# Seeding four banks before a rounding, an opening taken column half by column half, and the order of two side jobs

### What is the reference?

```python
# features (512, 2, 5128), W_ft (512, 5128), stm (512, 2, 1): here 1024 rows of features
w = jnp.einsum('bpf,mf->bpm', features, W_ft) + b_ft
accumulator = stm * w
l1_x = jnp.clip(accumulator, 0.0, 1.0).reshape(features.shape[0], -1)
l2_x = jnp.clip(l1_x @ W1.T + b1, 0.0, 1.0)
return l2_x @ W2.T + b2
```

### What was edited?

In the opening, the first half of the first X column half (columns 0 to 255) is rounded by ScalarE and columns 256 to 511 by VectorE; the A half of step 1 is rounded in two pieces; and in halves that are split, TensorE does all six products of column half 0 and then all six of column half 1. Before the fourth pass, ScalarE drains banks 0 to 3 and seeds them ahead of the rounding of step 61, and drains banks 4 to 7 behind it. The rest's W rows are rounded, lowered and copied before its X rows.

```diff
 def pieces(g, pos):
-    if (g, pos) == (0, 0) or (g < STAGED and pos == 1):
+    if pos == 0 and g < 2 or pos == 1 and g < STAGED:
         return (0, BANK), (BANK, COLS)
...
 # ScalarE, open_half
             for i, (a, b) in enumerate(pieces(g, 0)):
-                if i:
+                if g == 0 and i == 1:
                     sc.wait_ge(open_x_loaded[STAGED], 16)
+                if g == 0 and i == 0:
+                    b = SHARE                                  # 256
                 nc.scalar.activation(x_hi[:, g % HI, 0, a:b], open_x[:, g, a:b], ACT.Copy).then_inc(open_hi, 1)
...
-    def drain(f):
-        for b in range(8):
+    def drain(f, banks=range(8)):
+        for b in banks:
...
-                if 1 <= b <= 4:
-                    seed(b - 1)
+                if 2 <= b <= 3:
+                    seed(b - 2)
+                if b == 3:
+                    seed(2)
+                    seed(3)
...
     for g in range(OPEN, STEPS):
+        if g == 14:
+            sc.wait_ge(rest_signed, 1)
+            nc.scalar.activation(wr[:, :, :], wr_raw[:, :, :], ACT.Copy).then_inc(rest_hi, 1)
         if g == 15:
             sc.wait_ge(rest_loaded, 16 * 2)
             nc.scalar.activation(xr[:, :, :], xr_raw[:, :, :], ACT.Copy).then_inc(rest_hi, 1)
-            sc.wait_ge(rest_signed, 1)
-            nc.scalar.activation(wr[:, :, :], wr_raw[:, :, :], ACT.Copy).then_inc(rest_hi, 1)
...
+        if g == 3 * K_PAIRS + 1:
+            drain(2, range(4))
         if g == 3 * K_PAIRS + 2:
-            drain(2)
+            drain(2, range(4, 8))
         round_step(g)
...
 # VectorE, ahead of the opening (w_lo of half (0, 0) and TensorE wait for share_hi)
+    dve.wait_ge(open_x_loaded[0], 16)
+    nc.vector.tensor_copy(x_hi[:, 0, 0, SHARE:BANK], open_x[:, 0, SHARE:BANK]).then_inc(share_hi, 1)
...
 # VectorE, behind low_step(g): wr_low moves from g == 17 to g == 14, xr_low stays at g == 15
...
 # TensorE, open_products
-    for c in range(PERSP):
-        if split or c == 0:
-            pe.wait_ge(open_hi, before + 2 + c)
+    groups = ((0,), (1,)) if split else ((0, 1),)
+    for i, cs in enumerate(groups):
+        pe.wait_ge(open_hi, before + 2 + i)
+        for c in cs:
+            for m in range(2):
+                product(bank + m * 2 + c, wh, xh, m, c, g == 0)
+        pe.wait_ge(open_lo, before + 1)
         for m in range(2):
-            product(bank + m * 2 + c, wh, xh, m, c, g == 0)
-    pe.wait_ge(open_lo, before + 1)
-    for m in range(2):
-        for c in range(PERSP):
-            product(bank + m * 2 + c, wl, xh, m, c, False)
-    for c in range(PERSP):
-        if split or c == 0:
-            pe.wait_ge(open_lo, before + 2 + c)
-        for m in range(2):
-            mm = product(bank + m * 2 + c, wh, xl, m, c, False)
+            for c in cs:
+                product(bank + m * 2 + c, wl, xh, m, c, False)
+        pe.wait_ge(open_lo, before + 2 + i)
+        for c in cs:
+            for m in range(2):
+                mm = product(bank + m * 2 + c, wh, xl, m, c, False)
```

More of the change, by code:

```diff
@@ L28 @@
 BANK = 512
+SHARE = 256
 WARM_UP = 22
@@ L133, in feature_net @@
         open_lo = sem("open_lo")
+        share_hi = sem("share_hi")
         a_done = sem("a_done")
@@ L308, in _ @@
             pool.wait_ge(rest_low, 1)
+            for q in range(2 * R, P, 4 * R):
+                pool.dma_start(wr[q:q + 2 * R, :, :].bitcast(F32), wr_low[q:q + 2 * R, :, :].bitcast(F32))\
+                    .then_inc(rest_ready, 16)
+            pool.wait_ge(rest_low, 2)
             for q in range(R, P, 2 * R):
                 pool.dma_start(xr[q:q + R, :, :].bitcast(F32), xr_low[q:q + R, :, :].bitcast(F32))\
[L311 to L314, removed]
                     .then_inc(rest_ready, 16)
@@ L429, in open_low @@
                                         ALU.subtract).then_inc(open_lo, 1)
+                if (g, pos) == (0, 0):
+                    dve.wait_ge(share_hi, 1)
                 for i, (a, b) in enumerate(pieces(g, pos)):
@@ L532, in _ @@
                 low_step(g)
+                if g == 14:
+                    dve.wait_ge(rest_hi, 1)
+                    nc.vector.tensor_tensor(wr_low[:, :, :], wr_raw[:, :, :], wr[:, :, :].bitcast(F32),
+                                            ALU.subtract).then_inc(rest_low, 1)
                 if g == 15:
-                    dve.wait_ge(rest_hi, 1)
+                    dve.wait_ge(rest_hi, 2)
                     nc.vector.tensor_tensor(xr_low[:, :, :], xr_raw[:, :, :], xr[:, :, :].bitcast(F32),
[L536 to L539, removed]
                                             ALU.subtract).then_inc(rest_low, 1)
@@ L594, in open_products @@
                 split = len(pieces(g, pos)) > 1
-                for c in range(PERSP):
-                    if split or c == 0:
-                        pe.wait_ge(open_hi, before + 2 + c)
-                    for m in range(2):
-                        product(bank + m * 2 + c, wh, xh, m, c, g == 0)
-                pe.wait_ge(open_lo, before + 1)
-                for m in range(2):
-                    for c in range(PERSP):
-                        product(bank + m * 2 + c, wl, xh, m, c, False)
-                for c in range(PERSP):
-                    if split or c == 0:
-                        pe.wait_ge(open_lo, before + 2 + c)
-                    for m in range(2):
-                        mm = product(bank + m * 2 + c, wh, xl, m, c, False)
+                groups = ((0,), (1,)) if split else ((0, 1),)
+                if (g, pos) == (0, 0):
+                    pe.wait_ge(share_hi, 1)
+                for i, cs in enumerate(groups):
[4 more added lines that the diff above has]
+                    pe.wait_ge(open_lo, before + 1)
+                    for m in range(2):
+                        for c in cs:
[4 more added lines that the diff above has]
+                            mm = product(bank + m * 2 + c, wh, xl, m, c, False)
                 mm.then_inc(step_done if pos else a_done, 1)
```

### What did one profiled run look like?

The page is one execution under the profiler, slowest core; times in us unless marked ns, Lnnn a source line. Parts: engine busy times, 40 slices in busy tenths (PEclk is TensorE's granted clock), DMA queues, the critical chain, the costliest instruction groups (busy, mean ns, idle before and its releaser), DMA issues.

```text
span 398.3 us, 4742 instructions
## 1 busy us (share of the span) xinstructions
PE 394.0 (99%) x1798; PEld 320.9 (81%) x1798; DVE 346.6 (87%) x346; ACT 198.1 (50%) x202; POOL 14.0 (4%) x36
## 2 busy tenths in 40 slices
PE   8999999999999999999999999999999999999997
PEld 6888888888887888878888888888788887888865
DVE  3999999999899999999997799999789853899605
ACT  4575556743484454454444854334443349634410
POOL 1000042023000000000000000000000000000000
PEclk9999999999999999999999999999999999999999
DMA  8999979989986667676607799877566877684000
GB/s 271 396 398 399 399 237 375 325 244 220 285 338 228 224 241 258 219 243 239 225 0 259 239 358 360 329 276 264 190 239 233 249 227 242 219 250 132 0 2 1
DMA packets 30679, 97.90 MB, mean 246 GB/s; under 512 B 3929, under 2 KB 10081, under 8 KB 25217
## 3 DMA queue, kind: packets, MB, share of 16 engines
q1 hardware_dynamic: 29392, 95.18, 69.9%
q0 software_dynamic: 976, 2.17, 1.8%
q10 hardware_dynamic: 288, 0.26, 0.2%
HBM read 96.86 MB, written 0.00 MB: 243 GB/s over the span
## 4 chain that ended last, share of the span: by engine, by line
PE 96%; ACT 2%; DMA 1%; issue 0%; DVE 0%; SPq 0%; DVEq 0%; ACTq 0%
PE sums L583 94%; DMA open_x<-x_p 1%; ACT xs L387 1%; PE sums L682 1%; ACT sums L363 0%; ACT x_hi L359 0%; PE sums L674 0%; PE sums L691 0%; ACT x_hi L329 0%; ACT w_hi L354 0%; PE sums L699 0%; SPq L243 0%; PE sums L707 0%; DVE res L515 0%; DVE hid L509 0%
## 5 line engine op out<-in xcount | busy, mean ns | idle before, releaser
L583 PE MATMUL sums<-x_hi,w_hi 128*128 128x512 f32 x560 | 172.2, 390 | 0.8 <-ACT sums L363 0.7
L583 PE MATMUL sums<-x_hi,w_lo 128*128 128x512 f32 x560 | 171.2, 389 | 0.0
L583 PEld LDWEIGHTS sums<-x_hi,w_hi 128*128 128x128 f32 x560 | 104.8, 188 | 24.3 <-ACT sums L363 1.4
L583 PEld LDWEIGHTS sums<-x_hi,w_lo 128*128 128x128 f32 x560 | 105.1, 188 | 21.9
L359 ACT ACTIVATE x_hi<-xs 128x2048 fp32r<-128x2048 f32 x58 | 111.0, 1914 | 21.6 <-DVE xs L470 17.8
L583 PE MATMUL sums<-x_lo_home,w_hi 128*128 128x512 f32 x384 | 117.6, 389 | 0.0
L354 ACT ACTIVATE w_hi<-ws 128x512 fp32r<-128x512 f32 x58 | 36.9, 636 | 131.8 <-PE sums L583 120.2
L486 DVE TENSOR_TENSOR x_lo_home<-xs,x_hi 128x2048 fp32r<-128x2048 f32 x40 | 91.5, 2288 | 5.9 <-ACT x_hi L359 5.9
L583 PEld LDWEIGHTS sums<-x_lo_home,w_hi 128*128 128x128 f32 x384 | 72.1, 188 | 14.9
L483 DVE TENSOR_TENSOR w_lo<-ws,w_hi 128x512 fp32r<-128x512 f32 x58 | 39.9, 689 | 12.4 <-ACT w_hi L354 12.4
L470 DVE TENSOR_TENSOR xs<-xs 128x2048 f32<-128x2048 f32 x20 | 45.7, 2287 | 1.8 <-DMA xs<-x_p 1.8
(11 more groups left out here) (70 smaller groups left out, 168.6 us busy)
## 6 DMA issues: line engine op xcount, KB each, us to landing
xs<-x_p SPq DMA_DIRECT2D x40, 1024.0 KB, 5.8
xs<-x_p SPq DMA_DIRECT2D x56, 512.0 KB, 6.8
ws<-w_p SPq DMA_DIRECT2D x56, 256.0 KB, 3.6
ws<-w_p SPq DMA_DIRECT2D x44, 128.0 KB, 4.7
open_x<-x_p SPq DMA_DIRECT2D x3, 512.0 KB, 6.9
xr_raw<-x_rest POOLq DMA_DIRECT2D x1, 1024.0 KB, 8.5
stm_all<-stm SPq DMA_DIRECT2D x1, 1024.0 KB, 7.3
open_x<-x_p SPq DMA_DIRECT2D x2, 256.0 KB, 4.2
```

Source lines behind the costliest of these rows:

```text
L583: return nc.tensor.matmul(sums[:, bank, :], w[:, m * P:(m + 1) * P], x[:, c * BANK:(c + 1) * BANK], start=start, stop=stop, skip_group_che ...
```

### What were the times without the change?

| what | us |
|---|---|
| time, median of three | 400.18 (399.96 to 400.24) |
| the profiled execution's own time | 400.13 |
| its span in the profile | 398.3 |
| TensorE busy with matmuls | 394.0 (99% of the span) |
| VectorE busy | 346.6 (87%) |
| ScalarE busy | 198.1 (50%) |
| rounding both X tiles of a step, ScalarE L359, mean of one | 1.914 |
| low part of both X tiles of a step, VectorE L486, mean of one | 2.288 |

### What was expected?

TensorE, with matmuls 99% of the span, was taken to set the time, so only its holes could give time back. Opening 0.5 plus fourth pass 0.95 made 1.45 us, 400.18 to 398.7 us, range 398.3 to 399.3.

### Did it help?

New time over old: 0.9973, so close to no change.

| kernel | median, us | single times | ratio to before | 95% interval |
|---|---|---|---|---|
| before | 400.21 | 399.96 to 402.98 | | |
| changed | 399.35 | 398.17 to 400.39 | 0.9973 | 0.9961 to 0.9986 |

Three single times of disturbed executions, one of before at 440 us and two of the changed kernel above 650, are left out of the ranges and the ratio but count in the two medians, which without them are 400.18 and 399.26. The ratio says 1.1 us less, with 0.6 to 1.6 as its bounds. In this first series the changed kernel's times lay 2.2 us apart, those of before within 0.5 but for one. In a later series (the last two experiments) the changed kernel took 398.68.

A forecast was written before the change was run, and what follows sets the result against it.

The forecast's parts named there:

- The seeds: Start of the fourth pass: the first matmul into bank 3 waits behind the fourth seed; removing this gives 0.95 us.
- step 61's low part: Fourth pass: ready near 339.7, wanted by TensorE at 340.5, so no new wait but only 0.8 us to spare.
- The opening: Half step (0, 0): product order fills a hole, about 0.5 us; shared rounding adds 0 to 0.1.
- the whole hole: TensorE's idle time before the second half step at 8.77; doing column half 0's six products first fills it, about 0.5 us.
- The other term: Opening: rounding shared between ScalarE and VectorE brings 0 to 0.1 us, since warm-up matmuls run until about 5.5.
- The rest's order: Moves 0.96 us of VectorE work forward beside steps where VectorE is a step ahead: zero gain.
- two holes: TensorE's only recoverable time: one hole in the opening, about 0.5 us, and one at the fourth pass, 0.95 us.

The follow-up runs named there:

- the last two experiments: The changed kernel unchanged, and the same kernel with the rest's old order put back, run side by side on one chip: 398.68 us and 398.78 us.
- the second chip: Chip where the kernel before took 400.27 us, the changed kernel 398.68, and the changed kernel with the rest's old order 398.78.

### Why was the prediction right, and which terms it mis-sized?

**The main cause.** The kernel became faster chiefly because TensorE no longer waits for the fourth seed at the start of the fourth pass. Before, ScalarE first rounded step 61's operands and drained and seeded afterwards, and the product that opens bank 3 started at 337.13 us. In the timeline of before, the rounding, the first two drains and the product that follows the late one:

```profile
329.88 1.90 ACT L359 ACTIVATE x_hi<-xs 128x2048 fp32r<-128x2048 f32 x1
...
331.69 1.25 ACT L387 ACTIVATE xs<-sums,b_ft_col 128x512 f32<-128x512 f32 x2
...
337.47 0.63 PE L583 MATMUL sums<-x_lo_home,w_hi 128*128 128x512 f32 x2
```

With the drains and seeds of four banks ahead of that rounding, and nothing else changed, the kernel took 399.20 us against 400.22. The fourth pass, from its first product to the first layer, went from 50.22 to 49.13 us, and it had one or the other length, within 0.01, in all eight profiled executions: the long one in the three without this part, the short one in the five with it. This part also changed the order of the seeds among the drains. No run tests that alone, but an estimate from the rows says that the place is what counts: from the first drain to the end of the fourth seed took 5.39 us in the old order (331.69 to 337.08), so begun at 329.19, as in the changed kernel, it would end at 334.58, well before bank 3 is wanted near 335.3.

**The seeds: mechanism right, size a little small.** The prediction took the hole as 0.95 us, from the late start of a single product. The whole pass became 1.09 shorter. Most of the remaining 0.14 lies behind the waiting product, where the prediction stopped counting: the next one followed after 0.34 us instead of 0.23 (337.13 to 337.47). The forecast that step 61's low part would still have 0.8 us to spare held: it had 0.73.

**The opening: the total about right, 0.58 where 0.5 to 0.6 was forecast, its two terms less so.** Products by column half fill the time in which the second column half lands and is rounded. From the first rounding of W to the second half step's first product, kernels with the new opening took 3.69 to 3.78 us, those without 4.22 to 4.28. The prediction let the new order of products fill the whole hole, 0.5 us. It brought about 0.4: from the first product to that of the second half step took 3.23 to 3.28 us in the old order and 2.82 to 2.91 in the new, still above the 2.72 of twelve matmuls at TensorE's pitch. The other term was too small: rounding a quarter of the tile on VectorE brought 0.1 to 0.2, as the first product came 0.86 to 0.87 us behind the first rounding instead of 0.98 to 1.05. The prediction said that the warm-up matmuls, which run until about 5.5 us, leave it 0 to 0.1. That reason did not hold: the distance was 0.86 or 0.87 in all five executions with this part, whether the rounding began at 4.57 or 5.32, so the start follows the landing of W and not the warm-up. These two terms are split by the traces only; no run has one of them without the other. With the whole new opening and nothing else the kernel took 400.12 us against 400.22 (ratio 0.9981 to 1.0003), so its gain is shown by the traces and not by the times.

**The rest's order: forecast at nothing, measured at nothing.** Side by side on one chip, the changed kernel took 398.68 us and the same kernel with the old order of the rest 398.78; the new order alone gave 400.18 against 400.22.

**The step missed: a third hole in the profile before.** The prediction called for two holes only. There was another of 0.3 us near 126.2: the load of X for step 20 was late in that execution, VectorE waited 1.80 us for it near 102, never made that up in the first steps of the second pass, and TensorE waited for the low part of step 22. In the timeline of before, VectorE first, then TensorE:

```profile
103.75 2.29 DVE L470 TENSOR_TENSOR xs<-xs 128x2048 f32<-128x2048 f32 x1 [1.80 <-DMA xs<-x_p]
...
123.97 2.29 DVE L486 TENSOR_TENSOR x_lo_early<-xs,x_hi 128x2048 fp32r<-128x2048 f32 x1
```

```profile
125.75 0.61 PE L583 MATMUL sums<-x_hi,w_hi 128*128 128x512 f32 x2
126.40 0.70 PE L583 MATMUL sums<-x_lo_early,w_hi 128*128 128x512 f32 x2
```

It returned in one of the seven later profiles (wait 1.65 us, 0.4 more in the stretch from half step (1, 0) to step 60) and was absent where the wait was 1.1 us or less. It comes and goes with the load: the kernel with the new opening and seeds and the old order of the rest had it in one of its two profiles. The three profiles with the new order of the rest had waits of 0, 0 and 0.91, the five with the old one 1.80, 1.65, 1.09, 0 and 0. That is too few to say that the order has a part in it, and the hole is worth 0.3 to 0.4 us where it stands.

**The sum.** The two parts are worth 0.58 + 1.09 = 1.67 us, slightly more than the 1.45 forecast. On the second chip the medians lay 1.6 us apart, 398.68 against 400.27, and the ratio gave 1.9, with 1.2 to 2.6 as bounds. That 398.68 falls on the forecast of 398.7 is in part luck, as the two gains were together 0.2 above the forecast and a hole that comes and goes was not counted. In the first series the median was 399.35, 0.05 above the predicted range of 398.3 to 399.3, and 399.26, just inside it, without two times above 650 us; by that series' ratio the gain was 1.1 us, with 0.6 to 1.6 as bounds. That series held times from 398.17 to 400.39, and only its fastest execution left a trace. Part of such scatter is visible: W's first tile landed anywhere from 4.49 to 5.32 us in eight executions, and all that follows shifts with it once TensorE has no slack. That covers 0.8 us, not 2.2. The cause of the rest is open. The kernel before has it too: on the second chip seven of its seventeen times lay at 401.2 us or more and none between 400.42 and 401.21. The rest's order alone spread over 0.9 us, and the seeds alone over 2.4 beside 2.1 for the kernel before, so neither part stands out as its source.

### What carries over to other kernels?

When an engine that prepares a later step also has to release the engine that bounds the kernel, order its queue by deadline: eight operations of 0.6 us moved ahead of a rounding that had been done 9 us before its use (331.78 against 341.13) were worth 1.1 us. Where a tile arrives in pieces, finish all products of the first piece, low parts included, before touching the second; here that was worth about 0.4 us. And before a gain of 0.1 to 0.2% is judged from one profile, split the span at fixed events (first landing, start of a pass, end of a pass): the opening repeated within 0.1 us and the fourth pass within 0.01, where the totals of single executions differed by 2.

### What did the runs show of the hardware?

The landing of the first 128 KB of W, taken as the start of the rounding that waits for it, varied by 0.83 us between executions of nearly the same opening (4.49 to 5.32 us from the span's start, issued at 0.74 in each). The Trainium skill, on the page "DMA: Bandwidth & Descriptors", section "Latency and other measured facts", puts HBM access at 0.2 us on average and 2 us under high load; a spread of 0.8 us between executions would fit between those two figures, but no run here changed the load on HBM, so that this is its source is not shown.

A wait cost more than the idle time that its row shows. In the kernel before, the bracket of the waiting product says 0.69 us; by the starts it came 0.95 late, and the pass became 1.09 shorter when the wait went. Where matmuls overlap, distances between starts are the better measure.
